# Score halves issued one by one, between the turned scores of the other rows

### Which function is being tuned?

```python
def attention(query, context):                 # query = layernorm(x)
    q, k, v = heads(query @ Wq.T + bq), heads(context @ Wk.T + bk), heads(context @ Wv.T + bv)
    scores = einsum('bhqd,bhkd->bhqk', q, k) / sqrt(16) + relative_bias      # (8, 16, 512, 512)
    scores = where(key_padding_mask[:, None, None, :], scores, -inf)
    out = einsum('bhqk,bhkd->bhqd', softmax(scores), v)
    return merge_heads(out) @ Wo.T + bo

x = x + tanh(g_xattn[0]) * attention(layernorm(x), ctx_1024)
x = x + tanh(g_ffn[0]) * (gelu((layernorm(x) @ U1) @ V1 + b1) @ U2 @ V2 + b2)
```

### What does the change do?

`scores` and `turned_scores` are taken apart into halves (s = 0 on rows from 0, s = 1 on rows from 64). Each half of a score unit waits for its own bank: the half j waits for the vector engine to have read the last user of its own bank, where before both halves of a unit waited ahead of the first for the bank of the second. The order in a round changes from score pair, turned pair, turned pair, score pair, weigh, add_bias to: score half 0, turned half 1, turned half 0, score half 1, turned halves 0 and 1 of the second unit, score half 0 of the second unit, weigh, score half 1 of the second unit, add_bias. Work, operands and banks are the same.

```diff
+            def score_part(i, s):
+                e, qt, pair = i // 8, i % 8 // 2, i % 2
+                u, at, j = e % STACKS, SIDE * s, 2 * i + s
+                if i % 8 == 0 and s == 0:
+                    pe.wait_ge(stack_in[u], STACK_LOADS * (e // STACKS + 1))
+                if last_user(j) >= 0:
+                    pe.wait_ge(biased, last_user(j) + 1)
+                nc.tensor.matmul(ps[:, score_bank(j), :], q_st[at:at + ROWS_S, u, pair, qt * P:(qt + 1) * P],
+                                 k_st[at:at + ROWS_S, u, pair, :], start=True, stop=True).then_inc(scores_done, 1)
+
             def scores(i):
-                ...
-                if last_user(2 * i + 1) >= 0:
-                    pe.wait_ge(biased, last_user(2 * i + 1) + 1)
                 for s in range(2):
-                    ...
+                    score_part(i, s)
...
+            def turned_part(n, s):
                 e, (kt, pair) = n // 8, ORDER[n % 8]
+                u, at = e % STACKS, SIDE * s
+                return nc.tensor.matmul(ps[:, T_BANK + 2 * (n % 2) + s, :], k_st[at:at + ROWS_T, u, pair, kt * P:(kt + 1) * P],
+                                        q_st[at:at + ROWS_T, u, pair, :], start=False, stop=True, skip_group_check=(n % 2 == 1))
...
             for w in range(PERIODS):
-                if 2 * w + AHEAD < UNITS:
-                    scores(2 * w + AHEAD)
-                turned_scores(2 * w)
-                turned_scores(2 * w + 1)
-                if 2 * w + AHEAD + 1 < UNITS:
-                    scores(2 * w + AHEAD + 1)
+                more = 2 * w + AHEAD < UNITS
+                if more:
+                    score_part(2 * w + AHEAD, 0)
+                turned_ready(2 * w)
+                turned_part(2 * w, 1)
+                turned_part(2 * w, 0).then_inc(turned_done, 1)
+                if more:
+                    score_part(2 * w + AHEAD, 1)
+                turned_ready(2 * w + 1)
+                turned_part(2 * w + 1, 0)
+                turned_part(2 * w + 1, 1).then_inc(turned_done, 1)
+                if more:
+                    score_part(2 * w + AHEAD + 1, 0)
                 if w >= LAG:
                     weigh(w - LAG)
+                if more:
+                    score_part(2 * w + AHEAD + 1, 1)
                 if w + 1 < PERIODS:
                     add_bias(2 * w + 2)
```

More of the change, by code:

```diff
@@ L1027, in _ @@
                 project_queries(i)
-            def scores(i):
[L1030 to L1033, removed]
-                if last_user(2 * i + 1) >= 0:
-                    pe.wait_ge(biased, last_user(2 * i + 1) + 1)
+            def score_part(i, s):
[7 more added lines that the diff above has]
+                                 k_st[at:at + ROWS_S, u, pair, :], start=True, stop=True).then_inc(scores_done, 1)
+            def scores(i):
                 for s in range(2):
-                    at = SIDE * s
-                    nc.tensor.matmul(ps[:, score_bank(2 * i + s), :], q_st[at:at + ROWS_S, u, pair, qt * P:(qt + 1) * P],
-                                     k_st[at:at + ROWS_S, u, pair, :], start=True, stop=True).then_inc(scores_done, 1)
+                    score_part(i, s)
             def add_bias(n):
@@ L1050, in add_bias, with turned_ready @@
                                          turn[:, h % 2, c, kt * S:(kt + 1) * S], start=True, stop=False)
-            def turned_scores(n):
+            def turned_part(n, s):
                 e, (kt, pair) = n // 8, ORDER[n % 8]
-                u = e % STACKS
+                u, at = e % STACKS, SIDE * s
+                return nc.tensor.matmul(ps[:, T_BANK + 2 * (n % 2) + s, :], k_st[at:at + ROWS_T, u, pair, kt * P:(kt + 1) * P],
+                                        q_st[at:at + ROWS_T, u, pair, :], start=False, stop=True, skip_group_check=(n % 2 == 1))
+            def turned_ready(n):
+                e = n // 8
                 if n % 8 == 0:
@@ L1058, in turned_scores @@
                     pe.wait_ge(seeded, n // 2 + 1)
[L1059 to L1063, removed]
             def weigh(w):
```

### What did one profiled run look like?

How to read it: one execution, slowest core, us unless ns; L and a number is a source line. 1 busy time by engine, 2 the same in 40 slices (tenths; PEclk the granted TensorE clock), 3 DMA queues, 4 the chain that set the end, 5 groups by cost and what they waited for, 6 DMA issues and landing times.

```text
span 709.8 us, 12582 instructions
## 1 busy us (share of the span) xinstructions
PE 610.2 (86%) x4188; PEld 293.3 (41%) x4188; DVE 536.9 (76%) x1450; ACT 513.5 (72%) x601; POOL 218.4 (31%) x292
## 2 busy tenths in 40 slices
PE   8869974699998899899899899899988489888896
PEld 7658851233333333333233333333332346555563
DVE  4736657578998898998989989989971467776752
ACT  4647740479999899898998999899899255444443
POOL 5441112032441441441341341342302145332320
PEclk9989985579999999999999999999999799999999
DMA  6668993677797797797787788778624302233301
GB/s 207 215 221 288 359 363 125 162 167 193 188 238 192 174 222 187 176 223 189 175 211 194 182 203 204 183 186 215 145 75 128 132 2 90 89 90 89 90 30 59
DMA packets 80498, 121.73 MB, mean 172 GB/s; under 512 B 21545, under 2 KB 35241, under 8 KB 80434
## 3 DMA queue, kind: packets, MB, share of 16 engines
q10 hardware_dynamic: 34464, 61.49, 34.4%
q1 hardware_dynamic: 45842, 59.41, 29.1%
q0 software_dynamic: 128, 0.03, 0.0%
HBM read 78.39 MB, written 29.88 MB: 153 GB/s over the span
## 4 chain that ended last, share of the span: by engine, by line
PE 29%; DVE 19%; issue 17%; ACT 16%; DMA 8%; POOL 4%; ACTq 4%; SPq 2%; DVEq 0%; POOLq 0%
ACT p_sb L694 10%; PE ps L971 9%; PE ps L1074 6%; PE ps L1038 5%; ACT ps L568 4%; ACTq L686 3%; DVE t_sb L850 3%; PE ps L1049 3%; PE ps L1061 2%; DVE n_l L907 2%; DVE xn L779 2%; DMA c_in<-in_ctx_dram 2%; DVE mx L850 2%; DMA q_st<-m_rows_dram 2%; DVE stats L762 2%
## 5 line engine op out<-in xcount | busy, mean ns | idle before, releaser
L850 DVE CUSTOM_DVE_ANT_0 t_sb<-ps,bias_q 128x512 f32<-128x512 f32 x512 | 329.5, 686 | 51.0 <-PE ps L1038 29.3
L694 ACT ACTIVATE p_sb<-ps 128x1024 f32<-128x1024 f32 x256 | 251.5, 1021 | 43.2 <-PE ps L1061 29.0
L1038 PE MATMUL ps<-k_st,q_st 49*128 49x512 f32 x512 | 133.2, 518 | 35.8 <-DVE mx L850 20.6
L568 ACT ACTIVATE ps<-seed_t 128x1024 f32<-128x1024 f32 x128 | 131.8, 1030 | 26.4 <-DVE mx L850 21.4
L1074 PE MATMUL ps<-p_sb,v_all 128*17 128x512 f32 x1024 | 136.4, 605 | 0.7 <-ACT p_sb L694 0.7
L1061 PE MATMUL ps<-q_st,k_st 51*128 51x512 f32 x512 | 109.7, 449 | 21.6 <-ACT ps L568 19.9
L1038 PEld LDWEIGHTS ps<-k_st,q_st 49*128 49x128 f32 x512 | 50.1, 193 | 128.6 <-DVE mx L850 99.7
L1049 PE MATMUL ps<-turn,ident 96*32 96x512 bf16 x1024 | 81.2, 389 | 0.0
L1061 PEld LDWEIGHTS ps<-q_st,k_st 51*128 51x128 f32 x512 | 49.2, 189 | 72.5 <-ACT ps L568 67.3
L489 POOL TENSOR_TENSOR o_turned<-o_turned,o_recip 128x256 f32<-128x256 f32 x32 | 19.9, 623 | 151.9 <-DVE o_recip L868 151.9
L1049 PEld LDWEIGHTS ps<-turn,ident 96*32 96x32 bf16 x1024 | 29.5, 98 | 81.5 <-issue 54.1
(11 more groups left out here) (109 smaller groups left out, 894.6 us busy)
## 6 DMA issues: line engine op xcount, KB each, us to landing
bias_q<-xattn_relative_bias_dram ACTq DMA_DIRECT2D x56, 256.0 KB, 5.2
turn<-parts_t ACTq DMA_DIRECT2D x60, 192.0 KB, 3.7
qk_parts_dram<-even_parts SPq DMA_DIRECT2D x8, 1024.0 KB, 6.4
q_st<-qk_parts_dram SPq DMA_DIRECT2D x64, 128.0 KB, 4.1
values_dram<-o_sb SPq DMA_DIRECT2D x32, 256.0 KB, 3.8
seed_t<-in_bias_turned_dram ACTq DMA_DIRECT2D x30, 256.0 KB, 3.6
k_st<-qk_parts_dram ACTq DMA_DIRECT2D x58, 128.0 KB, 4.1
raw_t<-in_bias_turned_dram ACTq DMA_DIRECT2D x28, 256.0 KB, 4.9
```

The source lines that it names most:

```text
L568: return nc.scalar.activation(dst, src, ACT.Identity)
L694: nc.scalar.activation(p_sb[:, n % RING], ps[:, bank:bank + 2, :], ACT.Exp).then_inc(exp_done, 1)
L850: nc.vector.tensor_tensor_reduce(out=t_sb[:, s, :], in0=ps[:, score_bank(j), :], in1=bias_q[:, h % 2, qt, :], scale=1.0, scalar=LOWEST, op ...
L1038: nc.tensor.matmul(ps[:, score_bank(2 * i + s), :], q_st[at:at + ROWS_S, u, pair, qt * P:(qt + 1) * P], k_st[at:at + ROWS_S, u, pair, :], ...
```

### How long did it take before?

| | |
|---|---|
| median of 3 runs | 714.99 us (713.96 to 715.45) |
| profiled execution: its own time | 711.58 us |
| profiled execution: span of the core | 709.8 us |
| TensorE busy | 610.2 us, 86% of the span |
| VectorE busy | 536.9 us, 76% |
| ScalarE busy | 513.5 us, 72% |
| GpSimd busy | 218.4 us, 31% |
| mean granted TensorE clock | 0.949 of full speed |

### Did it help?

Change in run time: +2.3%.

The changed kernel took 733.58 us (median of 4 runs, 727.89 to 746.29), the kernel before, in 4 runs of its own, 715.22 us (713.96 to 716.62). The ratio is 1.023, with a 95% interval from 1.013 to 1.0329. The median holds every run; the ratio leaves out the longest, whose mean granted clock of TensorE was the lowest, 0.908. The profiled execution took 729.07 us against 711.58 us, its span is 727.3 us against 709.8 us: 17.5 us more.

The account below looks back on a forecast made before the run. The prediction took TensorE work to bound the attention loop: 2.96 + 0.40 = 3.36 us a round against 3.25, +14 us over 128 rounds, about +22 us with 0.06 us of waits a round; 737 us, between 717 and 748 us.

Parts of the forecast that it names:

- the 9% of idle time of TensorE: Attention loop: the most that feeding the vector engine earlier can return on TensorE is its idle time, 9% of a round.
- a pair costs as much as a half alone: Row-split matmuls in the attention loop: halves on different rows overlap, so a pair takes about as long as one, 0.43 us.
- five slots where there were four: Each attention round: three pairs and two lone halves, one before and one after the weighting, at 0.40 to 0.43 us each.
- This sum: TensorE per attention round: 2.96 + 0.40 = 3.36 us, over today's 3.25; +0.11 us a round, +14 us over 128 rounds.
- the strongest way to the other side: Attention loop: a lone half costs little, earlier scores save about half of 20.6 us, ending near 705 us; chance 0.17 faster.
- 22 us were expected: Whole attention loop, 128 rounds: +14 us of TensorE work plus 0.06 us of remaining waits a round, about +22 us.

### Why the time rose, and where the prediction was right and wrong

The main cause, shown: the change leaves one score half alone between the weighting matmuls and the bias matmuls of each round. With that one half moved ahead of the weighting, and all else of the change kept, the kernel took 715.16 us, like the 714.99 us of before; in the order of before with only the separate waits it took 713.99 us, and with that one half moved behind the weighting there, 729.97 us. In the profiles this half takes 0.54 us of TensorE time a round: 1.41 us against 0.87 us from the first weighting matmul to the first bias matmul.

Where the 17.5 us of the profiled execution lie: 7.2 us in 113 rounds at the full clock (3.329 us against 3.265 us a round), 6.1 us in the first six rounds (34.8 against 28.7 us), 0.8 us ahead of the loop, and about 3.4 us behind it, in the feed-forward stage, which no run explains. In the first rounds the clock stands at its lower level, 1.2 GHz, and a round takes 5.54 us against 4.99 us. One such round of the changed kernel and then one of before:

```profile
146.11 1.05 PE L1051 MATMUL ps<-turn,ident 96*32 96x512 bf16 x8
147.08 0.79 PE L1036 MATMUL ps<-k_st,q_st 49*128 49x512 f32 x1
149.09 1.91 PE L1076 MATMUL ps<-p_sb,v_all 128*17 128x512 f32 x8
150.93 0.79 PE L1036 MATMUL ps<-k_st,q_st 49*128 49x512 f32 x1
```

```profile
138.46 1.04 PE L1049 MATMUL ps<-turn,ident 96*32 96x512 bf16 x8
139.43 0.79 PE L1038 MATMUL ps<-k_st,q_st 49*128 49x512 f32 x2
141.77 1.91 PE L1074 MATMUL ps<-p_sb,v_all 128*17 128x512 f32 x8
143.45 1.08 PE L1049 MATMUL ps<-turn,ident 96*32 96x512 bf16 x8
```

The next bias matmuls of the changed kernel start at 151.65. So from weighting to bias it takes 2.56 us against 1.68 us at this level, 0.88 us more, and 0.33 us of it come back because the matmuls ahead of the weighting take 2.01 us against 2.34 us. In this execution the lower level also lasted longer, to 161.8 us against 149.8 us. That the change makes it last longer is not shown: with the late half alone in the old order it ended at 153.2 us. The clock bears on the other runs too: the longest, 746.29 us, had a mean clock of 0.908, which is about 137 us at the lower level by an estimate from the two levels, against about 72 us in the profile of before (0.949). The 65 us between them hold about 12 rounds of 5.54 us, each 2.2 us longer than the 3.33 us at the full clock: about 26 of its 31 us over before, if that time lay in the loop.

Step by step:

- The prediction said that no more than the 9% of idle time of TensorE can come back. It held, and less came back. With only the waits changed the kernel took 713.99 us, ratio 0.9988 (0.9961 to 1.0015). What holds the scores is that there are three banks, not that two halves waited jointly: in the kernel before, the fourth score half of a round needs the bank of the first. The first is issued at 420.42, the vector engine has read its bank at 421.65, and the fourth starts at 421.71, 1.29 us after the first.
- It said that halves on different rows run side by side, and that a pair costs as much as a half alone. This was right where it was tested: behind the weighting a pair and a lone half both take 1.41 us up to the bias.
- It counted five slots where there were four, at 0.40 to 0.43 us each (a slot is the time from the start of one half, or of a pair side by side, to the start of what follows). The count is right: three pairs and one lone half ahead of the weighting fill four slots, and one more half stands behind it. The size failed in two ways. Without a wait four slots take 1.14 us, 0.24 us for the shortest; the 0.43 us came from a stretch of the kernel before, 1.72 us for four slots, in which TensorE waited for the seed and for a bank (the two rows below). And the half behind the weighting costs not a slot but 0.54 us, about 0.3 us of it for leaving the form of the weighting and bias matmuls (narrow in columns, over 128 and 96 rows) and coming back. The two errors offset each other in part, 0.40 against 0.54, and that is luck.

```profile
401.55 0.19 PEld L1061 LDWEIGHTS ps<-q_st,k_st 51*128 51x128 f32 x2 [0.50 <-ACT ps L568]
402.04 0.19 PEld L1038 LDWEIGHTS ps<-k_st,q_st 49*128 49x128 f32 x2 [0.31 <-DVE mx L850]
```

- It added that 0.40 us to 2.96 us of TensorE work a round, and got 3.36 us, over the 3.25 us of a round before. This sum failed. 2.96 us is busy time, which counts the tails of matmuls while the engine waits for a bank; from one operation to the next, without waits, a round has about 2.56 us before and 3.06 to 3.10 us after. So the round of before was not held by TensorE's work. In its shortest form it was held by the loop through the bank, 1.29 us, and then 0.42, 0.87 and 0.55 us up to the weighting, the bias and the next round: 3.13 us. The run with the bias matmuls issued twice confirms that loop: 0.43 us more on it made the shortest round 3.56 us and the kernel 753.62 us. The changed order takes the wait for the bank away (its fourth half comes a microsecond later, when its bank has been read), and its shortest round is 3.08 us, even less than before. So the least round fell by 0.05 us while the mean rose by 0.06 us. TensorE had some 0.57 us of slack in a round and now has next to none, and each late seed or exponential is now added to the round. That last link is argued from the rounds. Two runs support it: the changed order with 0.2 us less of TensorE work, half of the bias matmuls left out, has a steady round of 3.222 us at full clock, against 3.318; and with a pair behind the weighting and so one slot fewer ahead of it the kernel took 717.9 us, although the 1.41 us are there too.
- As the strongest way to the other side it named that a half alone costs little, and then about 705 us. No kernel came near that: the half costs 0.54 us, and the earlier scores alone gave nothing measurable.
- The forecast of 737 us was close to 733.58 us in part by luck: 22 us were expected in full-clock rounds, over all 128, where 7 us were found in 113 (the last eight rounds have no scores). The rest is the lower clock at the start and what lies outside the loop, and the forecast had no term for either. The spread, 727.89 to 746.29 us, was not foreseen: the runs' mean granted clocks were 0.943, 0.941, 0.928 and 0.908 in the order of their times.

### What carries over to other kernels?

Keep matmuls that use the array in the same form together: one row-split matmul between the weighting and the bias matmuls cost its slot and 0.3 us more here, and two of them side by side cost no more than one. Before a wait is removed, find what the freed engine would do in the time; here TensorE's wait on a bank was its slack, and the order that filled it left it almost none. Take an engine's load from starts in a stretch without waits, not from its busy share.

### What did the runs show of the hardware?

The clock of TensorE can fall in the middle of a loop and stay down. In the changed kernel with half of its bias matmuls left out, the engine was idle for 0.83 us of the 3.5 us before 381.5 us, the granted clock went to its lower level, 1.2 GHz, and stayed there for 235 us, in which the matmul rows leave no gap. It rose at 617 us, five microseconds after the last score matmul. With the late half alone in the old order, the profiled execution had such a stretch of 30.7 us at 504.8 us, within an idle gap of 1.64 us that ended at 505.14 us. The kernel before had idle gaps of up to 1.01 us in the loop and its clock did not fall between 150 and 556 us, so a gap by itself is not enough, and what decides is open. The Trainium skill, "TensorE: Matmul & The Clock Gate", section "What's actually happening", says that the throttled state is the default and that activity releases it; the trace does not agree in this case, as 235 us of matmuls without a gap in the rows did not release it. In the changed kernel, too, the engine was busy without a gap from 138 to 161.8 us at 1.2 GHz before the clock rose. All three kernels with a long or late lower clock (the changed one, with and without the half of the bias, and the old order with the late half) have a lone row-half matmul behind the weighting; the kernel with the score pair there kept within 714.43 to 720.46 us in 10 runs. This is a coincidence of few runs, not a cause that was tested.
